# Turned input, transfer order, zero matmuls and GpSimd's waits in the head of an attention and expert layer

## The edit

The host hands x over turned (`x_turned`, features by rows), in two transfers straight into `xT`, and only the three tiles needed later as rows (`x_near`). PE's transposes and the two copies out of PSUM are gone. `w_attn` comes in two halves; the order of ScalarE's transfers is new, with `cols` and `head_mean` in front. A one-column copy on ScalarE stands ahead of its first wait for data. The numbers of zero matmuls are changed, and two are added in the maxima. The q stacks of pair 1 are issued ahead of the first shift row, the k stacks of pair 1 ahead of the last block's parts. GpSimd clears `v_stage` earlier and no longer waits for `k_minus` before the last block's parts. VectorE's two casts (`bias_sel`, `ident16`) come after `k_minus`.

```diff
-X_WARM = 5
-WARM_UP, GN_WARM, LN_WARM = 8, 5, 13
-STACK_WARM, START_WARM = (2, 5, 1, 5), 6
+WARM_UP, GN_WARM, LN_WARM = 9, 5, 13
+STACK_WARM, START_WARM = (1, 9, 0, 4), 6
...
         def _(sp):
-            sp.dma_start(x_in[:, 0:half, :], t["x_rolled"][0:half * P].rearrange("(t p) d -> p t d", p=P)).then_inc(z["ld_x0"], 16)
-            sp.dma_start(w_attn[:], t["w_attn"][:]).then_inc(z["ld_w"], 16)
+            sp.dma_start(xT[:, 0:512], t["x_turned"][:, 0:512]).then_inc(z["ld_x0"], 16)
+            sp.dma_start(w_attn[:, 0:2, :], t["w_attn"][:, 0:2, :]).then_inc(z["ld_w"], 16)
             sp.dma_start(bias_f[:], t["biases"][:]).then_inc(z["bias_ld"], 16)
             sp.dma_start(pick[:]...).then_inc(z["ld_pick"], 16)
+            sp.dma_start(w_attn[:, 2:4, :], t["w_attn"][:, 2:4, :]).then_inc(z["ld_vo"], 16)
...
-            for n, (side, c) in enumerate(PROJ):
+            def parts_to_rows(n):
+                side, c = PROJ[n]
                 sp.wait_ge(z[f"parts{n}"], 1)
...
-            sp.wait_ge(z["parts_out"], 16 * 4 * 3)
...
+            for n in range(3):
+                parts_to_rows(n)
+            sp.wait_ge(z["parts_out"], 16 * 3 * 3)
             stacks(1, (1,))
+            parts_to_rows(3)
+            sp.wait_ge(z["parts_out"], 16 * 4 * 3)
+            stacks(1, (0,))
             for u in range(UNITS):
                 shift_rows(u)
-                if u == 0:
-                    stacks(1, (0,))
...
         def _(g):
             g.memset(bias_rows[:], 0.0).then_inc(z["bias_zero"], 1)
+            g.memset(v_stage[:], 0.0).then_inc(z["vst"], 1)
             g.wait_ge(z["bias_ld"], 16)
...
-            g.memset(v_stage[:], 0.0).then_inc(z["vst"], 1)
...
-            g.wait_ge(z["k_minus"], 1)
             g.wait_ge(z["q32_last"], 1)
...
         def _(act):
-            act.dma_start(ident[:], t["ident"][:]).then_inc(z["ld_ident"], 16)
-            act.dma_start(x_in[:, half:, :], t["x_rolled"][half * P:]...).then_inc(z["ld_x1"], 16)
             act.dma_start(cols[:], t["cols"][:]).then_inc(z["ld_cols"], 16)
-            act.dma_start(head_mean[:], t["head_mean"][:]).then_inc(z["ld_small"], 16)
+            act.dma_start(head_mean[:], t["head_mean"][:]).then_inc(z["ld_mean"], 16)
+            act.dma_start(xT[:, 512:1024], t["x_turned"][:, 512:1024]).then_inc(z["ld_x1"], 16)
+            act.dma_start(ident[:], t["ident"][:]).then_inc(z["ld_ident"], 16)
             act.dma_start(sel32[:], t["bias_sel"][:]).then_inc(z["ld_small"], 16)
-            act.wait_ge(z["xT_ps"], 1)
-            nc.scalar.copy(xT[:, 0:512], ps[:, 0, :]).then_inc(z["xT_sb0"], 1)
+            act.dma_start(x_in[:], t["x_near"][:].rearrange("(t p) d -> p t d", p=P)).then_inc(z["ld_near"], 16)
...
+            act.wait_ge(z["warm"], 1)
+            nc.scalar.copy(spare[:, 0:1], warm[:, 0:1])
             act.wait_ge(z["ld_cols"], 16)
             first_part(0)
...
         def _(v):
-            v.wait_ge(z["xT_ps"], 2)
-            v.tensor_copy(xT[:, 512:1024], ps[:, 1, :]).then_inc(z["xT_sb1"], 1)
...
             third_part(0)
-            v.wait_ge(z["ld_small"], 16 * 2)
-            v.tensor_copy(bias_sel[:], sel32[:]).then_inc(z["idents"], 1)
-            v.tensor_copy(ident16[:], ident[:]).then_inc(z["idents"], 1)
             rest(1)
...
             v.tensor_scalar(k_minus[:], ...).then_inc(z["k_minus"], 1)
+            v.wait_ge(z["ld_small"], 16)
+            v.wait_ge(z["ld_ident"], 16)
+            v.tensor_copy(bias_sel[:], sel32[:]).then_inc(z["idents"], 1)
+            v.tensor_copy(ident16[:], ident[:]).then_inc(z["idents"], 1)
...
             keep_warm(WARM_UP)
-            pe.wait_ge(z["ld_ident"], 16)
-            for c in range(2):
-                pe.wait_ge(z[f"ld_x{c}"], 16)
-                for n in range(4):
-                    m = tr(ps[:, c, n * P:(n + 1) * P], x_in[:, 4 * c + n, :], ident[:])
-                m.then_inc(z["xT_ps"], 1)
-                if c == 0:
-                    keep_warm(X_WARM)
             pe.wait_ge(z["ld_w"], 16)
             for n, (side, c) in enumerate(PROJ):
-                pe.wait_ge(z[f"xT_sb{c}"], 1)
+                pe.wait_ge(z[f"ld_x{c}"], 16)
                 mm(ps[:, PROJ_BANK[n], :], w_attn[:, 1 - side, :], xT[:, c * 512:(c + 1) * 512], start=True, stop=True).then_inc(z["proj_ps"], 1)
                 if n == 0:
-                    pe.wait_ge(z["ld_small"], 16 * 2)
+                    pe.wait_ge(z["ld_mean"], 16)
...
                 for n in V_AFTER.get(b, ()):
                     project_v(n)
+                if b == 2:
+                    keep_warm(2)
...
-        per_core.append({"x_rolled": rolled, **near_constants(first)})
+        per_core.append({"x_turned": rolled.T, "x_near": rolled[0:NEAR * P], **near_constants(first)})
```

More of the change, by code:

```diff
@@ L104, in differential_attention @@
         cols = sb("cols", [P, 9])
+        spare = sb("spare", [P, 2], BF16)
         warm = sb("warm", [P, 512], BF16)
@@ L150, in differential_attention @@
         HALF_BANK, GN_BANK = (3, 4), (5, 4)
-        names = ("bias_ld bias_split bias_zero bias_in ld_x0 ld_x1 ld_ident ld_w ld_small ld_cols ld_pick warm idents xT_ps xT_sb0 xT_sb1 lam_ps lam_e lam_v lam_done "
+        names = ("bias_ld bias_split bias_zero bias_in ld_x0 ld_x1 ld_ident ld_w ld_small ld_cols ld_pick ld_vo ld_near ld_mean warm idents lam_ps lam_e lam_v lam_done "
                  "dve_c proj_ps q32 q32_last last_parts part0 rest part1 parts0 parts1 parts2 parts3  parts_out picked_ps picked stacks_ld0 stacks_ld1 stacks_ld2 vps v_sb vst "
@@ L189, in _ @@
         def _(sp):
-            half = TILES // 2
-            sp.dma_start(x_in[:, 0:half, :], t["x_rolled"][0:half * P].rearrange("(t p) d -> p t d", p=P)).then_inc(z["ld_x0"], 16)
-            sp.dma_start(w_attn[:], t["w_attn"][:]).then_inc(z["ld_w"], 16)
+            sp.dma_start(xT[:, 0:512], t["x_turned"][:, 0:512]).then_inc(z["ld_x0"], 16)
+            sp.dma_start(w_attn[:, 0:2, :], t["w_attn"][:, 0:2, :]).then_inc(z["ld_w"], 16)
             sp.dma_start(bias_f[:], t["biases"][:]).then_inc(z["bias_ld"], 16)
             sp.dma_start(pick[:].rearrange("p a c n -> p (a c n)").bitcast(F32), t["pick"][:]).then_inc(z["ld_pick"], 16)
+            sp.dma_start(w_attn[:, 2:4, :], t["w_attn"][:, 2:4, :]).then_inc(z["ld_vo"], 16)
             for a in range(2):
@@ L312, in _ @@
         def _(act):
-            half = TILES // 2
+            act.dma_start(cols[:], t["cols"][:]).then_inc(z["ld_cols"], 16)
+            act.dma_start(head_mean[:], t["head_mean"][:]).then_inc(z["ld_mean"], 16)
+            act.dma_start(xT[:, 512:1024], t["x_turned"][:, 512:1024]).then_inc(z["ld_x1"], 16)
             act.dma_start(ident[:], t["ident"][:]).then_inc(z["ld_ident"], 16)
-            act.dma_start(x_in[:, half:, :], t["x_rolled"][half * P:].rearrange("(t p) d -> p t d", p=P)).then_inc(z["ld_x1"], 16)
-            act.dma_start(cols[:], t["cols"][:]).then_inc(z["ld_cols"], 16)
-            act.dma_start(head_mean[:], t["head_mean"][:]).then_inc(z["ld_small"], 16)
             act.dma_start(sel32[:], t["bias_sel"][:]).then_inc(z["ld_small"], 16)
-            act.wait_ge(z["xT_ps"], 1)
-            nc.scalar.copy(xT[:, 0:512], ps[:, 0, :]).then_inc(z["xT_sb0"], 1)
+            act.dma_start(x_in[:], t["x_near"][:].rearrange("(t p) d -> p t d", p=P)).then_inc(z["ld_near"], 16)
             def first_part(n):
@@ L593, in _ @@
             v.scalar_tensor_tensor(gn_shift[:], gn_mean[:], gn_diff[:, 0:1], cols[:, 7:8], ALU.mult, ALU.add).then_inc(z["gn_norm"], 1)
+            v.wait_ge(z["ld_near"], 16)
             def add(k):
@@ L767, in project_v @@
                 if n == 0:
+                    pe.wait_ge(z["ld_vo"], 16)
                     pe.wait_ge(z["bias_in"], 16 * 3)
@@ L1705, in sb @@
             return ctx.enter_context(nc.sbuf_tensor(name, shape, dt))
-        x1 = sb("x1", [P, TILES, D])
+        x1 = sb("x1", [P, NEAR, D])
         ident = sb("ident", [P, P])
```

## What the kernel has to compute

```python
# x: (2, 1024, 128); 16 heads of 8
q, k, v = x @ Wq + bq, x @ Wk + bk, x @ Wv + bv
lam = exp((lq1 * lk1).sum(-1)) - exp((lq2 * lk2).sum(-1)) + 0.8
attn = softmax(einsum('bihd,bjhd->bhij', q, k) * dh ** -0.5 * lam)
out = einsum('bhij,bjhd->bihd', attn, v)
# group norm of out over (sequence, head features), times gn_w, plus gn_b
y = normed.reshape(b, s, d) @ Wo + bo
x = layernorm(x + y)
x = layernorm(x + ffn(x))     # windowed attention, then 4 of 32 experts
```

## Baseline

| | |
|---|---|
| time, median of 3 | 301.23 us (301.08 to 303.07) |
| profiled execution | 297.95 us; span of its slowest core 296.2 us |
| spans of the eight cores | 293.8 to 296.2 us |
| busy in the span | PE 94%, VectorE 78%, ScalarE 68%, GpSimd 25% |
| granted TensorE clock, 0 to 40 us | 1.00 of full speed |
| busy from 4 to 8 us | PE 3.22, ScalarE 1.09, VectorE 0, GpSimd 0 us |
| ScalarE's table load | starts at 3.22 us, takes 1.28 us |
| first scores (L704) | 32.12 us |

### One profiled run, no edit

The page is one execution under the profiler, slowest core; times in us unless marked ns, Lnnn a source line. Parts: engine busy times, 40 slices in busy tenths (PEclk is TensorE's granted clock), DMA queues, the critical chain, the costliest instruction groups (busy, mean ns, idle before and its releaser), DMA issues. The chain is left out here.

```text
span 296.2 us, 6142 instructions; the slowest of 8 cores (293.8 to 296.2 us)
## 1 busy us (share of the span) xinstructions
PE 277.6 (94%) x2279; PEld 127.7 (43%) x2287; DVE 230.2 (78%) x411; ACT 202.3 (68%) x346; POOL 75.5 (25%) x127
## 2 busy tenths in 40 slices
PE   7889899999999989999999999988988998999992
PEld 3323223223322222232223232445555575899991
DVE  0668799999999889999998960457689653998772
ACT  2468588888888878888888899312579742965420
POOL 2641000000030092133300700034367522522100
PEclk9999999999999999999999999999999999999998
DMA  6184214334764000000000000005500000097400
GB/s 128 50 288 130 81 34 135 106 98 108 203 162 113 1 5 1 3 3 0 2 1 3 0 3 5 0 0 137 168 0 2 0 4 0 8 206 257 141 0 18
DMA packets 20169, 19.28 MB, mean 65 GB/s; under 512 B 2904, under 2 KB 17256, under 8 KB 20136
## 3 DMA queue, kind: packets, MB, share of 16 engines
q1 hardware_dynamic: 19036, 18.43, 21.8%
q10 hardware_dynamic: 1104, 0.46, 0.7%
HBM read 15.50 MB, written 3.31 MB: 64 GB/s over the span
## 5 line engine op out<-in xcount | busy, mean ns | idle before, releaser
L420 ACT ACTIVATE e_ring<-ps 128x1024 f32<-128x1024 f32 x128 | 129.7, 1027 | 23.3 <-PE ps L704 19.6
L525 DVE TENSOR_REDUCE neg_parts<-ps 128x2 f32<-128x1024 f32 x114 | 135.3, 1220 | 7.1 <-PE ps L686 4.7
L724 PE MATMUL ps<-e_ring,v_stage 128*32 128x256 f32 x1024 | 81.4, 391 | 0.0
L686 PE MATMUL ps<-k_stack,q_stack 48*128 48x512 bf16 x256 | 49.0, 383 | 2.3 <-DMA q_stack<-qk_rows 1.2
L704 PE MATMUL ps<-q_stack,k_stack 50*128 50x512 bf16 x256 | 49.5, 386 | 0.3 <-DMA q_stack<-shiftT 0.3
L704 PEld LDWEIGHTS ps<-q_stack,k_stack 50*128 50x128 bf16 x256 | 12.2, 92 | 51.8 <-issue 30.1
L724 PEld LDWEIGHTS ps<-e_ring,v_stage 128*32 128x32 f32 x1024 | 20.3, 108 | 31.2 <-issue 28.6
L278 POOL CAST shift<-neg_top 128x8 bf16<-128x8 f32 x15 | 2.8, 190 | 99.6 <-DVE neg_top L491 86.1
L686 PEld LDWEIGHTS ps<-k_stack,q_stack 48*128 48x128 bf16 x256 | 12.4, 93 | 24.8 <-ACT e_ring L420 13.0
L1503 ACT ACTIVATE silu<-ps_e 128x256 f32<-128x256 f32 x32 | 12.3, 386 | 14.7 <-PE ps_e L1656 14.5
L636 PE MATMUL ps<-warm 128*128 128x512 bf16 x65 | 18.7, 416 | 1.6 <-DVE warm L438 1.2
(11 more groups left out here) (229 smaller groups left out, 381.9 us busy)
## 6 DMA issues: line engine op xcount, KB each, us to landing
w_raw<-in_L_ffn_W_up SPq DMA_DIRECT2D x6, 512.0 KB, 8.2
share_all<-share_rows SPq DMA_DIRECT2D x6, 512.0 KB, 5.5
w_down<-in_L_ffn_W_down SPq DMA_DIRECT2D x4, 512.0 KB, 5.4
qk_rows<-parts SPq DMA_DIRECT2D x4, 384.0 KB, 2.8
k_stack<-qk_rows SPq DMA_DIRECT2D x14, 96.0 KB
q_stack<-qk_rows SPq DMA_DIRECT2D x14, 96.0 KB
qk_rows<-parts SPq DMA_DIRECT2D x4, 256.0 KB, 3.2
parts<-in_L_ffn_W_up SPq DMA_DIRECT2D x4, 256.0 KB, 5.5
```

The costliest lines, as they stand in the source:

```text
L420: nc.scalar.activation(e_ring[:, i % E_RING], slot(S_ITEM[i]), ACT.Exp).then_inc(z["e_done"], 1)
L525: v.tensor_reduce(neg_parts[:].rearrange("p r t c a -> p (r t c) a")[:, at, :], slot(M_ITEM[b]), AX.X, ALU.max, negate=True).then_inc(z["m ...
L686: m = mm(slot(item)[:, a, :], q_stack[rows, pair, q0:q0 + P], k_stack[rows, pair, 512 * c:512 * c + 512], start=True, stop=not less)
L724: m = mm(ps[row:row + 32, bank, at:at + 256].rearrange("p (t q) -> p t q", t=2), v_stage[:, kt, 2 * V_ORDER.index(pair) + a, :], e, start= ...
```

## A guess before measuring

The prediction took the first 36 us, a chain of single steps, as what the change acts on, with later throughput work only shifted. Gains of 2.6 + 1.2 = 3.8 us off 301.23 gave 297.4 us, range 295.4 to 299.8.

## Measured

Change in run time: +3.1%.

The changed kernel took 312.25 us (median of 4 executions, 308.77 to 313.59) against 301.15 us before (4, 300.49 to 303.07): ratio 1.0311, interval 1.0208 to 1.0415, 3.1% slower.

The account below looks back on a forecast made before the run.

Parts of the forecast that it names:

- 2.6 us at the first projection: Start of the head: without transposes, the first projection needs only x's first half and half the weights, starting at about 6.5, not 9.15 us.
- 1.2 us at a stack wait: Before the maxima at 34.76 us: pair 1's query stacks leave ahead of the shift row, so the 1.17 us wait should go.
- the engines keep their pace behind them: Condition on the forecast of 297.4 us: ScalarE, VectorE and PE keep their pace in the maxima stage.
- GpSimd's wait "adds nothing of its own": GpSimd's 4.9 us wait for k_minus is cut, letting stacks leave earlier; not a wait of PE, so no separate gain.
- The strongest way to a loss that it named: Small transfers and weights hold the first projection near 8.5 us, nine zero matmuls sit on the path: about 301.5 us.

## Afterwards

### Why the prediction was wrong

It forecast 297.4 us from two gains, 2.6 us at the first projection and 1.2 us at a stack wait, on the condition that the engines keep their pace behind them. The measured 312.25 us (301.15 us before) comes from that condition, which failed: TensorE's granted clock fell. The forecast had read a clock of 1.00 in every stretch of the head and took it as given; none of its paths to a loss went through the clock.

- **The main cause.** In the four executions of the first runs 20 of 32 core executions had a mean clock of 0.880 to 0.902. In the profiled one four cores lay at 0.81 for about 160 us, from 10.7 to 11.1 us on, and took 306.8 to 311.8 us; the other four took 293.3 to 294.8 us. Three of the four were at 0.50 for 14 to 20 us besides. What set the 0.81 off is not settled, nor that the change did. Kernels with a part of the change each had no core below 0.945 in 31 later executions on one chip, but the whole change did not run beside them, and the kernel before had four such cores there in 1 of 25 executions. The same changed kernel on two more chips had such cores in 1 of 14, and took 302.96 us (301.73 us before) and 301.13 us (303.25 us before): no loss clear of noise. So the 3.1% stands for the first runs alone, in which the kernel before took at most 303.07 us in 4 executions; which chip they ran on is not on record. The Trainium skill, "TensorE: Matmul & The Clock Gate", Part 1 (the clock gate), says that a peak-current limiter takes a whole die to 13/16 (0.81), and that operands of zeros do not trip it. The 0.81 agrees. That the whole die goes does not agree with this profile: cores 0, 1, 4 and 5 fell, 2, 3, 6 and 7 did not. No run here singles out the zeros: with all of the change but the turned x, the new zero matmuls included, no core of 80 lay below 0.945, but with the turned x alone none of 88 did either.
- **A second loss of clock, in part shown.** On the other chips 7 of 32 and 10 of 80 core executions of the changed kernel fell to 0.50 for some 20 us (read from their mean clock, 0.945 to 0.97) and took some 6 us longer (299.6 and 299.8 us against 292.9 to 295.1 us in one execution). The metric is the slowest of eight cores, so one fall is enough. PE pauses for up to 1.0 us there ahead of the maxima, which need k_minus from VectorE. With five more zero matmuls in that pause none of 80 fell so, and the median went from 301.13 to 298.83 us; with GpSimd's wait for k_minus put back alone none of 80 did, and it was 299.15 us. So in this kernel these falls hang on the pause. That they are a loss against the kernel before is not shown: on the same chip it had 16 of 200 such core executions and took 303.25 us, and no profile shows where its own falls begin. The pause is not enough by itself, either: with x as before it stands some 2 us later, is 0.23 to 1.00 us long, and 1 of 80 fell. Nor does it explain all: in the first profile cores 0, 1 and 5, already at 0.81, fell to 0.50 with pauses of only 0.16 to 0.22 us, and with the turned x alone all eight cores of the profile fell for 3.4 us after another pause, of 0.96 to 1.87 us, ahead of the matmuls that make pair 0's second stack.
- **GpSimd's wait "adds nothing of its own": wrong.** Taken out, it put GpSimd's subtraction beside k_minus, which went from 0.29 to 1.07 us on PE's path. With the wait back alone it took 0.29 us again. The Trainium skill, "SBUF — State Buffer", in the section on the bandwidth-pool intuition, says that GpSimd and a VectorE operation that uses two ports do not run at the same time, and that one blocks fully; the trace fits, k_minus ending 0.13 us after the subtraction.
- **The stack wait of 1.2 us: smaller, gone, and replaced.** 1.17 us was read on the slowest core; seven cores before waited 0.63 to 1.31 us and one not at all, 0.8 us in the mean. The stacks now leave ahead of the shift row, on one queue in order. The row was ready 1.6 us earlier and left at 27.80 us as before (27.81 us), and PE waited 1.16 us for it. With GpSimd's wait put back the maxima began earlier still, that wait was 1.27 to 3.68 us on six cores, and cores at full clock gained nothing.
- **The first projection, 2.6 us: right as a mean, with luck.** The forecast went from 9.15 us, the slowest core's start, to an estimate of 6.5 us. That core began at 5.28 us, 3.9 us earlier, and the mean over eight cores went from 8.16 to 5.56 us: a start 1 us too late on either side. Little of it went through. The first scores began 0.4 us earlier (31.3 to 30.9 us, means of eight cores before and of the four not at 0.81 after), and on later chips cores at full clock ended 1.0 us earlier (294.5 to 293.5 us), 1.6 us with the turned x alone (292.9 us). So without any loss of clock the sum would have come out at about a quarter of the forecast gain (an estimate, 1.0 of 3.8 us).
- **The strongest way to a loss that it named**, late transfers and nine zero matmuls on the path, was not the one: w_attn's halves landed in 4.6 us. From the start of the nine zeros to the second stack took 2.05 us at full clock, with five zeros and a pause behind them 1.82 to 1.96 us, so the four more cost 0.1 to 0.2 us. With five in place of nine the median was 303.72 us beside 302.96 us, from 6 and 4 executions.

### What to carry to other kernels

Ahead of a sum of gains on eight cores, read the granted clock of every core over many executions and count how often one falls: the slowest of eight pays for each fall, and on the cores that fell a pause of 1 us by the timeline went with a loss of some 6 us by the clock. Moving work of GpSimd earlier is free only if nothing on the path of VectorE runs beside it. What goes ahead in a queue that issues in order delays what was next: look up when the next transfer leaves, not when its data is ready. And read a term on all cores: the slowest core's start and wait were not the mean.

### What the runs showed of the hardware

- Once at 0.81, a core stayed there for about 160 us, with a stretch at 0.50 inside (14 to 20 us on three of the four, 3.4 us on one): the four cores came back at 170 to 171 us with PE busy 2.00 of 2 us around it, in the middle of the scores and the products with v.
- A core at 0.50 stayed there for some 20 us although its PE had no idle time in the records (12.00 of 12 us), and rose at 36 to 40 us, where the scores and the products with v had begun. On other cores a fall at the same place ended after 3.4 or 6.8 us.
- The kernel before falls, too: 30 of 504 core executions on three chips lay at 0.945 to 0.97 and 27 more above 0.97 to 0.98, and 27 of 63 executions had at least one core at 0.97 or below. Its medians of 301.15 to 303.25 us, the base of the forecast among them, hold that, beside 297.5 to 298.2 us for its best executions on these chips.
